# A linear-attention and gated-FFN layer on eight cores: a new order of loads and of every engine's steps

**Trace summary.** How to read it: one execution, slowest core, us unless ns; L and a number is a source line. 1 busy time by engine, 2 the same in 40 slices (tenths; PEclk the granted TensorE clock), 3 DMA queues, 4 the chain that set the end, 5 groups by cost and what they waited for, 6 DMA issues and landing times.

```text
span 143.8 us, 2999 instructions; the slowest of 8 cores (135.9 to 143.8 us)
## 1 busy us (share of the span) xinstructions
PE 127.6 (89%) x1228; PEld 66.9 (47%) x1228; DVE 96.3 (67%) x199; ACT 80.3 (56%) x125; POOL 8.1 (6%) x12
## 2 busy tenths in 40 slices
PE   6947968899999999996959299999999999999990
PEld 2415633444434455544625035764474564445460
DVE  0299897999999999849949914998620183000394
ACT  4599996899993699738707156445262303001300
POOL 2012000050000000000000500000031000000000
PEclk9995999999999999999999959999999999999999
DMA  4999999999100019999399920000000000000043
GB/s 88 233 322 303 280 211 408 316 303 329 80 0 0 0 58 284 323 325 351 126 284 284 369 91 5 5 0 0 5 0 5 0 0 5 0 0 5 0 157 135
DMA packets 6205, 20.45 MB, mean 142 GB/s; under 512 B 688, under 2 KB 1072, under 8 KB 5936
## 3 DMA queue, kind: packets, MB, share of 16 engines
q1 hardware_dynamic: 6048, 20.20, 44.7%
q10 hardware_dynamic: 144, 0.07, 0.4%
HBM read 19.21 MB, written 1.05 MB: 141 GB/s over the span
## 4 chain that ended last, share of the span: by engine, by line
PE 47%; DMA 20%; DVE 19%; issue 7%; SPq 5%; ACT 1%; DVEq 0%
DMA ring<-in_w_gating 12%; DMA decay<-in_decay 8%; PE s_ps L796 8%; DVE wl L489 5%; PE job_ps L782 5%; PE up_ps L702 5%; PE gate_ps L702 5%; PE job_ps L675 4%; PE y_ps L757 4%; PE s_ps L725 4%; PE y_ps L749 3%; PE up_ps L782 2%; PE gate_ps L782 2%; SPq L297 2%; PE job_ps L796 2%
## 5 line engine op out<-in xcount | busy, mean ns | idle before, releaser
L702 PE MATMUL up_ps<-x,wg 128*128 128x512 fp8e4 x64 | 17.0, 387 | 3.0 <-issue 3.0
L702 PE MATMUL gate_ps<-x,wg 128*128 128x512 fp8e4 (+1 forms) x68 | 16.5, 367 | 2.0 <-ACT gate L419 1.3
L419 ACT ACTIVATE act<-up_ps 128x512 bf16<-128x512 f32 x16 | 9.5, 594 | 10.6 <-PE up_ps L702 10.6
L419 ACT ACTIVATE gate<-gate_ps 128x512 bf16<-128x512 f32 x16 | 9.5, 592 | 5.9 <-PE gate_ps L702 5.9
L796 PE MATMUL s_ps<-wpT,yT 128*128 128x512 f32 (+1 forms) x32 | 11.8, 513 | 0.0
L702 PEld LDWEIGHTS up_ps<-x,wg 128*128 128x128 f16 x64 | 6.2, 98 | 10.6 <-issue 3.5
L617 DVE SCALAR_TENSOR_TENSOR xn<-s_ps,trig 128x512 f32<-128x512 f32 (+1 forms) x4 | 2.3, 586 | 13.0 <-PE s_ps L796 13.0
L330 POOL TENSOR_TENSOR q_dec<-q_rot,dec 128x768 f32<-128x768 f32 x3 | 5.6, 1878 | 89.0 <-PE y_ps L757 73.6
L354 ACT ACTIVATE wg<-ring 128x1024 f16<-128x1024 f32 x9 | 9.5, 1055 | 2.0 <-DMA ring<-in_w_gating 2.0
L581 DVE TENSOR_TENSOR st<-s_ps,decay 128x2048 f32<-128x2048 f32 x4 | 9.2, 2288 | 1.9 <-DMA decay<-in_decay 1.8
L387 ACT ACTIVATE gate<-gate 128x512 bf16<-128x512 bf16 x16 | 9.9, 627 | 0.2
(11 more groups left out here) (104 smaller groups left out, 253.9 us busy)
## 6 DMA issues: line engine op xcount, KB each, us to landing
ring<-in_w_gating SPq DMA_DIRECT2D x16, 512.0 KB, 8.5
ring<-in_w_linear SPq DMA_DIRECT2D x8, 512.0 KB, 8.9
wl<-in_w_qkv SPq DMA_DIRECT2D x4, 512.0 KB, 11.8
xin<-in_x SPq DMA_DIRECT2D x4, 256.0 KB, 7.1
yT<-in_w_qkv SPq DMA_DIRECT2D x2, 512.0 KB, 16.9
decay<-in_decay SPq DMA_DIRECT2D x1, 1024.0 KB, 11.4
wpT<-in_w_proj SPq DMA_DIRECT2D x1, 1024.0 KB, 14.5
out<-xn SPq DMA_DIRECT2D x3, 256.0 KB, 2.0
```

Source lines behind the costliest of these rows:

```text
L419: nc.scalar.activation(slot, ps[:, :], ACT.Copy, scale=1.0 / F8).then_inc(ready, 1)
L702: ins = nc.tensor.matmul(ps[:, c * CH:(c + size) * CH], wg8[:, n % W8_RING, i, kb, :], x8[:, c:c + size, kb, :], start=kb == 0, stop=kb == ...
```

**Starting point.**

| | before |
|---|---|
| time, median of 3 runs | 145.93 us (144.81 to 146.78) |
| the profiled execution's own time | 145.62 us |
| its span, slowest core (all cores) | 143.8 us (135.9 to 143.8) |
| TensorE busy (matmuls) | 127.6 us, 89% |
| VectorE busy | 96.3 us, 67% |
| ScalarE busy | 80.3 us, 56% |
| GpSimd busy | 8.1 us, 6% |
| DMA | 20.45 MB, mean 142 GB/s |

**Reference program.**

```python
def lightning_attn(q, k, v, slopes, chunk=128):      # per head, e = 32
    scores = einsum('bhid,bhjd->bhij', qi, ki) * diag_decay
    o = einsum('bhij,bhjv->bhiv', scores, vi) + einsum('bhid,bhdv->bhiv', qi * q_decay, state)
    state = block_decay * state + einsum('bhjd,bhjv->bhdv', ki * k_decay, vi)

xn = layernorm(x)                                     # x: (8, 512, 512) f32
q, k, v = split(xn @ w_qkv.T)                         # 16 heads of 32
q, k = [concat(a * cos(theta * t), a * sin(theta * t)) for a in (q, k)]
s = lightning_attn(q, k, v, slopes) @ w_proj.T        # f32
gate, up = [qdot(xn, w) for w in w_gating]            # float8_e4m3 operands, bf16 result, 512 -> 2048
f = qdot(gelu(gate) * up, w_linear)                   # 2048 -> 512
out = x + s * silu(f)
```

**Modification.** Only the ORDER table differs; all the steps are the same, but one: qdec (q times its decay) of groups 1 and 3 moves from GpSimd to VectorE, and that of group 2 from VectorE to GpSimd. On the load queue (sp) the four x tiles come first, then q's weights w.0 and w.1, then five gating pieces, then the weights of k and v; the decay table follows piece 8 and w_proj piece 9; the linear pieces come after all gating pieces. Since the order of loads also says which ring buffer a piece uses and which step must free it, those waits move with it.

```diff
--- before.py
+++ after.py
@@ -69,43 +69,43 @@
 ORDER = {
     "pe": """
         warm.0 warm.1 warm.2 xt.0 xt.1 warm.3 xt.2 xt.3 warm.4 ffn.0 spread.0 ffn.1 q.0 ffn.2 spread.1 q.1 ffn.3
-        k.0 spread.2 ffn.4 k.1 ffn.5 v.0 v.1 v.2 v.3 ffn.6 kt.0 k.2 score.0 ffn.7 k.3 ffn.8 kt.1 kv.0 ffn.9
-        score.1 kv.1 ffn.10 y.0 ffn.11 q.2 kt.2 ffn.12 kv.2 score.2 ffn.13 y.1 ffn.14 q.3 ffn.15 y.2 kt.3 lin.0
-        lin.1 score.3 kv.3 lin.2 most.0 most.1 most.2 y.3 lin.3 rest.0 rest.1 rest.2 most.3 rest.3
+        k.0 spread.2 ffn.4 k.1 ffn.5 v.0 ffn.6 v.1 v.2 v.3 k.2 kt.0 ffn.7 kv.0 score.0 ffn.8 k.3 kt.1 ffn.9
+        score.1 ffn.10 y.0 ffn.11 kv.1 q.2 kt.2 ffn.12 kv.2 score.2 ffn.13 y.1 ffn.14 q.3 kt.3 ffn.15 kv.3
+        score.3 y.2 lin.0 most.0 y.3 most.1 rest.0 rest.1 most.2 lin.1 lin.2 lin.3 rest.2 most.3 rest.3
     """,
     "act": """
-        angle.0 turn.0 angle.1 turn.1 scale.0 angle.2 angle.3 abs.0 table.0 xh.0 x8.0 x8.1 xh.1 x8.2 x8.3
-        scale.1 xh.2 xh.3 up.0 gate.0 gelu.0 gate.1 scale.2 up.1 w_high.1 w_high.2 scale.3 gate.2 scale.4 up.2
-        w_high.4 w_high.3 scale.5 w_high.6 up.3 gate.3 gelu.1 scale.7 gelu.2 gelu.3 turn.2 gate.4 up.4 scale.8
-        gelu.4 turn.3 w_high.7 gate.5 gelu.5 up.5 vtok.0 vtok.1 abs.1 table.1 vtok.2 vtok.3 abs.2 abs.3 up.6
-        k_tok.0 table.2 table.3 gate.6 gelu.6 up.7 gate.7 gelu.7 scale.100 up.8 gate.8 gelu.8 k_tok.1 scale.12
-        gate.9 up.9 gelu.9 gate.10 up.10 gelu.10 scale.104 yv.0 up.11 scale.106 scale.107 gate.11 gelu.11
-        k_tok.2 up.12 gate.12 gelu.12 gate.13 up.13 gelu.13 yv.1 up.14 gate.14 gelu.14 up.15 gate.15 gelu.15
-        yv.2 k_tok.3 ffnev.0 tanh.0 ffnev.1 tanh.1 ffnev.2 tanh.2 yv.3 ffnev.3 tanh.3
+        angle.0 turn.0 angle.1 angle.2 angle.3 turn.1 abs.0 table.0 x8.0 x8.1 xh.0 scale.0 x8.2 x8.3 xh.1 xh.2
+        xh.3 scale.2 up.0 gate.0 scale.3 w_high.1 gelu.0 up.1 gate.1 gelu.1 turn.2 turn.3 up.2 w_high.4 gate.2
+        gelu.2 scale.5 up.3 gate.3 gelu.3 scale.7 w_high.6 w_high.7 up.4 gate.4 gelu.4 w_high.10 w_high.11
+        scale.8 gate.5 gelu.5 up.5 vtok.0 scale.10 abs.1 up.6 table.1 abs.2 abs.3 vtok.1 vtok.2 table.2 vtok.3
+        table.3 gate.6 gelu.6 k_tok.0 up.7 scale.11 gate.7 gelu.7 gate.8 gelu.8 up.8 k_tok.1 up.9 gate.9 gelu.9
+        scale.101 w_high.3 gate.10 gelu.10 up.10 scale.14 yv.0 gate.11 gelu.11 up.11 scale.103 k_tok.2 gate.12
+        gelu.12 up.12 scale.104 gate.13 gelu.13 up.13 scale.107 yv.1 up.14 gate.14 gelu.14 k_tok.3 up.15 gate.15
+        gelu.15 yv.2 ffnev.0 tanh.0 yv.3 ffnev.1 tanh.1 ffnev.2 tanh.2 ffnev.3 tanh.3
     """,
     "dve": """
-        bn.0 reduce.0 clamp.0 bn.1 aggr.0 bn.2 round.0 norm.0 bn.3 norm.1 aggr.1 top.0 norm.2 norm.3 xl.0 top.1
-        xl.1 pair.0 diag.0 round.1 xl.2 xl.3 w_scale.0 w_scale.1 w_scale.2 w_high.0 w_low.0 top.2 top.3 round.2
-        pair.1 diag.1 rotq.0 w_low.1 w_low.2 round.3 w_scale.3 w_scale.4 w_scale.5 w_scale.6 w_scale.7 top.4
-        w_high.5 w_low.4 top.5 pair.2 diag.2 w_low.5 round.4 round.5 rotk.0 w_scale.8 w_scale.9 w_scale.10
-        w_high.8 w_high.9 w_high.10 w_low.8 w_high.11 w_low.9 w_low.10 w_low.11 w_scale.11 old_back.0 scale.9
-        w_low.3 w_low.6 w_low.7 reduce.1 reduce.2 reduce.3 clamp.1 v_dec.0 v_dec.1 clamp.2 clamp.3 scale.6
-        round.6 round.7 rotk.1 v_dec.2 scale.10 round.8 round.9 round.10 rotq.1 mul.0 mul.1 mul.2 rotk.2 cast.0
-        cast.1 cast.2 mul.3 cast.3 act.0 act.1 scale.11 act.2 act.3 st.0 rotk.3 scale.101 round.11 mul.4 cast.4
-        act.4 state.0 mul.5 mul.6 scale.13 mul.7 scale.102 mul.8 state.1 mul.9 cast.5 act.5 cast.6 act.6 cast.7
-        cast.8 act.7 act.8 scale.103 mul.10 round.12 round.13 round.100 st.1 round.101 round.102 round.103
-        round.104 cast.9 cast.10 act.9 rotq.2 scale.14 mul.11 cast.11 act.10 act.11 state.2 scale.15 mul.12
-        cast.12 act.12 scale.105 round.105 round.106 round.107 round.14 round.15 mul.13 cast.13 act.13 qdec.2
-        st.2 mul.14 cast.14 rotq.3 act.14 mul.15 cast.15 act.15 gated.0 gated.1 st.3 state.3 gated.2 out.0 out.1
-        out.2 gated.3 out.3
+        bn.0 reduce.0 bn.1 clamp.0 aggr.0 bn.2 bn.3 norm.0 norm.1 aggr.1 top.0 norm.2 norm.3 top.1 pair.0
+        round.0 diag.0 xl.0 scale.1 round.1 xl.1 xl.2 w_scale.0 xl.3 w_scale.1 w_scale.2 w_high.0 w_low.0
+        w_low.1 round.2 top.2 top.3 pair.1 diag.1 rotq.0 w_scale.3 w_scale.4 w_scale.5 w_scale.6 scale.4 round.3
+        round.4 w_low.4 w_scale.7 top.4 top.5 round.5 pair.2 diag.2 w_high.5 w_low.5 rotk.0 w_scale.8 w_low.6
+        w_scale.9 w_scale.10 w_scale.11 old_back.0 w_high.8 w_high.9 w_low.8 w_low.9 w_low.10 w_low.11 w_low.7
+        scale.9 scale.6 round.6 round.7 round.8 round.9 reduce.1 v_dec.0 clamp.1 reduce.2 clamp.2 round.10
+        reduce.3 clamp.3 rotk.1 rotq.1 v_dec.1 v_dec.2 mul.0 mul.1 mul.2 mul.3 mul.4 mul.5 cast.0 cast.1 rotk.2
+        mul.6 act.0 act.1 cast.2 act.2 state.0 cast.3 round.11 cast.4 cast.5 act.3 act.4 mul.7 cast.6 act.5
+        act.6 st.0 scale.12 mul.8 rotk.3 scale.100 round.12 cast.7 scale.13 act.7 round.13 cast.8 act.8 mul.9
+        cast.9 act.9 w_high.2 w_low.2 w_low.3 scale.102 mul.10 cast.10 act.10 round.14 st.1 state.1 mul.11
+        qdec.1 scale.15 round.15 rotq.2 round.100 round.101 round.102 state.2 round.103 mul.12 cast.11 act.11
+        cast.12 act.12 round.104 scale.105 round.105 scale.106 mul.13 cast.13 round.106 st.2 round.107 act.13
+        mul.14 cast.14 rotq.3 act.14 state.3 mul.15 cast.15 act.15 qdec.3 st.3 gated.0 out.0 gated.1 out.1
+        gated.2 out.2 gated.3 out.3
     """,
     "pool": """
-        rstd.0 rstd.1 qdec.0 qdec.1 qdec.3
+        rstd.0 rstd.1 qdec.0 qdec.2
     """,
     "sp": """
-        xload.0 load.0 xload.1 xload.2 xload.3 w.0 w.1 load.1 w.2 w.3 w.4 load.2 w.5 load.3 load.4 small.0
-        load.5 load.6 load.7 load.8 load.9 load.10 load.11 load.12 load.13 decay.0 load.100 load.101 w_proj.0
-        load.102 load.103 load.104 load.105 load.106 load.107 load.14 load.15 store.0 store.1 store.2 store.3
+        xload.0 xload.1 xload.2 xload.3 w.0 w.1 load.0 load.1 load.2 load.3 load.4 w.2 w.3 w.4 w.5 small.0
+        load.5 load.6 load.7 load.8 decay.0 load.9 w_proj.0 load.10 load.11 load.12 load.13 load.14 load.15
+        load.100 load.101 load.102 load.103 load.104 load.105 load.106 load.107 store.0 store.1 store.2 store.3
     """,
 }
 
```

**After the run.** The edit saved 3.5% of the run time.

The kernel took 140.50 us (median of 4 runs, 139.99 to 140.58), against 145.87 us for the kernel before (median of 4 runs): ratio 0.965, 95% interval 0.959 to 0.971. Some executions of a kernel fall into a slower state of the chip; ratios here leave those out, so a ratio need not be that of two medians. The forecast of 142.2 us had the direction and held the time in its range; the gain, 5.4 us, is larger than the 3.7 us that it summed. The spans of the eight cores went from 135.9 to 143.8 us to 134.8 to 138.7 us. The slowest core is now core 4.

What follows compares the result with a forecast made beforehand. The prediction took TensorE to set the end, gapless from 84 us, so gain had to come from idle time before: 145.9 - 2.9 (64 to 84 us) - 0.8 (start) = 142.2 us, range 138.8 to 146.4.

Steps and rivals of the forecast that it cites:

- What bounds the kernel: TensorE sets the end, without a gap from 84 us on; 6.2 us idle between 64 and 84 us could be won.
- The wait for the decay table: Before its first masked score tile VectorE waits 1.81 us for the table; issuing it earlier makes this wait vanish.
- The issue gaps: TensorE's gaps of 3.0 and 1.8 us between 64 and 84 us, put down to issue alone; only part counted on.
- the middle: TensorE's stretch from 64 to 84 us: of 6.2 us idle there, 2.9 us booked as gain.
- The start: TensorE waits 3.1 us for normalised x; x tiles come earlier in the queue, but VectorE is busy: 0.8 us booked.
- its other side: k's weights queue deeper, VectorE waits at about 22 us, issue gaps stay: 149.2 us; slower by over 2% given 0.14.

**Why the prediction was right, and what it mis-sized.**

**Main cause.** TensorE lost 3.0 and 1.8 us inside groups of matmuls on the slowest core of the kernel before because the next 16 KB block of its own instructions landed late, behind a burst of transfers; 8.06 MB were moved between 56 and 90 us. Six of the eight cores had such gaps; on the other two the same burst held linear pieces back, and TensorE waited 2.6 and 0.7 us for ScalarE, which waited for them. The change moves the decay table and w_proj ahead of that stretch and spreads the linear pieces, 4.23 MB remain there, and TensorE's idle time from the end of v on falls from 6.24 to 2.22 us. Four measurements carry this. With only a quarter of each linear piece loaded in the kernel before, and the late table kept, it took 140.64 us (ratio 0.957, interval 0.950 to 0.965), the whole of the change's gain; the same cut in the changed kernel gave 139.16 us (ratio to the kernel before 0.952, interval 0.941 to 0.963, beside 0.965 without it). Eight more matmuls at the start moved both gaps by exactly eight matmuls. Every such gap before ended 1.3 to 1.5 us after a code block had landed. And the packet of the second gap's block set out 1 to 5 matmuls ahead of that block's first on the five cores with the longer gaps, but some 90 ahead, on all eight, with the light pieces. The first of these measurements thins what delays code and pieces alike; that it was code on the slowest core is read from its trace and from the shift by eight matmuls.

**What bounds the kernel: right in the main.** The forecast said that TensorE has no gap from 84 us on, and it looked for the gain in 6.2 us of idle time ahead of that. 4.0 us came from there. Most of a further 1.5 us came from the work right behind 84 us, which had run at half clock and which the forecast put at nothing.

**The wait for the decay table: right, and it reached further.** VectorE's 1.81 us wait vanished. With the table and w_proj alone moved ahead in the kernel before, it took 142.95 us (ratio 0.973, interval 0.966 to 0.980): most of the gain, since these 2 MB were also part of the burst. What stayed was a wait of 0.8 to 2.4 us near 80 us on every core, in which ScalarE held a finished tile while it waited for linear pieces: where the code came in time, the late pieces held TensorE. No core of the changed kernel has it; there the linear pieces come behind all gating pieces, and pieces and evictions stand in another order. How the remaining gain divides among the single steps of the new orders, the move of qdec between GpSimd and VectorE included, was not tried.

**The issue gaps: the mis-sized term.** Having put them down to issue alone, at a time of heavy DMA traffic, the forecast booked 2.9 us of the 6.2 us, counting on part of them only. Idle time fell by 4.0 us. The gaps gave some 3.5 us of this, 4.82 us together before and one of 1.27 us after; the waits behind VectorE gave 0.5, 1.43 us before and 0.94 after. The forecast also left out what a gap costs afterwards: behind the 3.0 us gap the granted clock was at half speed for 3.4 us, and twelve matmuls took 3.83 us instead of 2.59. No such stretch is left on the slowest core after. So the middle gave 5.5 us where 2.9 were booked.

**The start: booked 0.8 us, arrived nothing.** The first FFN matmul did start 1.84 us earlier, but by the end of v the slowest core was 0.4 us behind the slowest core of before. The trace points to the reason that the forecast had named for its other side, k's weights deeper in the queue; VectorE's row of the changed kernel shows it:

```profile
24.29 1.22 DVE L516 TENSOR_REDUCE wmax<-wl 128x1 f32<-128x1024 f32 x1 [1.64 <-DMA wl<-in_w_qkv]
```

That wait came where it was named, at about 22 us, and the chain of waits puts 12% of its span on this transfer; but the middle did not keep its gaps, so the slower time of 149.2 us did not follow (the terms named for it, 145.9 us and a slip of 2 to 3 us, add up to 147.9 to 148.9). Nor can the head of the load queue be judged alone. With only the new head in the kernel before, the ratio was 1.030 (interval 1.018 to 1.043); with only the old head in the changed kernel 163.89 us (ratio 1.115), and 141.6 to 144.7 us of span, against 134.8 to 138.7, on the four cores that kept their clock. Each engine order waits, early in its list, for the piece that its own queue brings early.

**The sum.** Booked: 2.9 + 0.8 = 3.7 us. Measured between the slowest spans: 4.0 + 1.5 in the middle, less 0.4 up to v, 5.1 us. The time of 140.5 us lies 1.7 us under the forecast. Two errors of opposite sign made it that near, 2.6 us too little booked in the middle and 1.2 us too much at the start; that part is luck.

**What to carry to other kernels.**

A gap inside a group of matmuls that waits for no semaphore, and that stands at the same instruction on several cores (here six of eight), is worth a look at the code packets among the DMA records: if one lands shortly before the gap ends (here 1.3 to 1.5 us), thinning out the transfers of that stretch is the first thing to try. A table that is needed late can go into a stretch in which the DMA engines would idle, rather than into the burst ahead of its use; here that was worth a ratio of 0.973 with w_proj moved along. The order of the queue and the orders of the engines that wait for it are one thing; half of such a change can lose where the whole wins.

**What the hardware showed that was not expected.**

The instruction stream of TensorE is itself a load: 126 matmuls with their weight loads, which ran in the 6.2 us between the two gaps, use up one block of 16 KB. A late block cost up to 3.0 us in the kernel before, 3.1 us with the code shifted by 8 matmuls, and 5.2 us with the new head of the load queue alone.

With the old head of the queue in the changed kernel, cores 0, 1, 4 and 5 ran from 34 us to their end at a granted clock of 0.81, a value between the two levels of 0.5 and 1.0; their 128x512 float16 matmuls then came every 0.26 us instead of every 0.215, and their spans were 162 us, against 142 to 145 us on the other four. It was so in the profiled execution. The four timed runs lie between 163.7 and 164.6 us, and by their mean clocks (0.82 to 0.84 beside 0.95 to 0.98) the held cores were 0, 1, 4 and 5 in two of them, 2 to 5 in one and 2 to 7 in one: always whole pairs of neighbours. In the Trainium skill, "TensorE: Matmul & The Clock Gate" (Part 1, on the peak-current limiter) states that the limiter takes a whole die to 13/16 once three of its cores run dense matmuls. The value agrees, 0.81; the extent does not, as two cores of each die were held and two were not in the profiled execution, and no core of the kernels before and after, with all eight at work, was held at all. What set it off here stays open: the four had waited 5.7 to 6.7 us for ScalarE at about 20 us, but cores 3 and 6 waited 7.8 and 6.9 us there and kept their clock.
